# Evicting the first group's values on ScalarE in stage 1 of an attention and MLP kernel

### What does this kernel compute?

```python
# x: [4, 4096, 1024] float32; 16 heads of 64
x = x + attn(layernorm(x))     # below
x = x + ffn(layernorm(x))      # three blocks of two 4-bit linears with LoRA, layernorm, gelu

def attn(x):
    q = (x @ Wq.T + bq)        # split into heads
    k = (x @ Wk.T + bk)
    v = (x @ Wv.T + bv)
    q, k = rope(q), rope(k)
    scores = einsum("bhsd,bhed->bhse", q, k) / sqrt(64)
    out = einsum("bhse,bhed->bhsd", softmax(scores), v)
    return out @ Wo.T + bo
```

### What was edited?

The 16 evictions of values in stage 1 leave VectorE. ScalarE does them with an activation (Identity) from the same bank into the same tile. In turn k ScalarE evicts the V uses of turn k - 2, behind its copies to XT; those of the last turns come after the loop. They count a semaphore of their own, `v1_free`. TensorE waits for `v1_free` or `aux_free`, by the kind of the use that had the bank before; `freed(u)` gives both counts. All later waits on `aux_free` are 16 lower. The rest of the order on VectorE, the matmuls and their banks stay as they are.

```diff
--- before.py
+++ after.py
@@ -108,6 +108,8 @@
     return NUSE + [r for r, item in enumerate(REST) if item == ("O", i)][0]
 NFIRST = sum(len(f) for f in FIRST) + 8
 
+NV1 = 16
+
 
 def last_v_use(g):
 
@@ -178,6 +180,7 @@
 
         aux_full = sem("aux_full")
         aux_free = sem("aux_free")
+        v1_free = sem("v1_free")
         wqk_ld = sems("wqk_ld", 2)
         wv_ld = sems("wv_ld", 2)
         raw_done = sem("raw_done")
@@ -525,6 +528,12 @@
                     for item in AFTER[k]:
                         order.append((k, item[0], item[1]))
                 assert len(order) == NFIRST - 2
+
+                def freed(u):
+
+                    n = sum(kind == "V" for (k, kind, arg) in order[:u + 1])
+                    return n, u + 1 - n
+
 
                 def p1_pe(t):
                     t.wait_ge(c_mats, 16)
@@ -553,7 +562,10 @@
                             if u == 3:
                                 t.wait_ge(b1_mm, 3)
                             if u >= 4:
-                                t.wait_ge(aux_free, u - 3)
+                                if order[u - 4][1] == "V":
+                                    t.wait_ge(v1_free, freed(u - 4)[0])
+                                else:
+                                    t.wait_ge(aux_free, freed(u - 4)[1])
                             if kind == "N":
                                 if arg == 5:
                                     t.wait_ge(sqq_done, 1)
@@ -568,14 +580,21 @@
                             u += 1
                     t.wait_ge(mx_done, 1)
                     t.wait_ge(c_id, 16)
-                    t.wait_ge(aux_free, u)
+                    t.wait_ge(aux_free, u - NV1)
+                    t.wait_ge(v1_free, NV1)
                     bound_t(t, u)
                     u += 1
                     t.wait_ge(pm_done, 1)
-                    t.wait_ge(aux_free, u - 1)
+                    t.wait_ge(aux_free, u - 1 - NV1)
                     bound_b(t, u)
                     u += 1
                     assert u == NFIRST
+
+                def evict_v(s, arg, u):
+
+                    s.wait_ge(aux_full, u + 1)
+                    s.activation(vb[:, arg * 512:arg * 512 + 512], ybank(u), AF.Identity
+                                 ).then_inc(v1_free, 1)
 
                 def p1_act(s):
                     s.wait_ge(c_cols, 16)
@@ -602,6 +621,12 @@
                                 s.activation(XT3[:, :, g * 128:(g + 1) * 128],
                                              tbank(g).rearrange("p (c t) -> p c t", c=NCH),
                                              AF.Identity).then_inc(x_t, 1)
+                        for u, (ko, kind, arg) in enumerate(order):
+                            if kind == "V" and ko + 2 == k:
+                                evict_v(s, arg, u)
+                    for u, (ko, kind, arg) in enumerate(order):
+                        if kind == "V" and ko + 2 >= 18:
+                            evict_v(s, arg, u)
                     bound_bias(s, 0)
 
                 def p1_dve(v):
@@ -637,8 +662,8 @@
 
                     def evict(kind, arg, u):
                         if kind == "V":
-                            evict_proj(v, 0, kind, arg, u, ybank(u))
-                        elif kind == "N":
+                            return
+                        if kind == "N":
                             norm1_max(arg, u)
                         else:
                             r = RG[(kind, arg // 2)]
@@ -802,7 +827,7 @@
                     if k == 0:
                         t.wait_ge(exp_done, NS)
                     if k == 8:
-                        t.wait_ge(aux_free, NUSE + len(REST))
+                        t.wait_ge(aux_free, NUSE + len(REST) - NV1)
                     if k >= 2:
                         t.wait_ge(hT_done, k - 1)
                     for c in range(NCH):
...
```

More of the change, by code:

```diff
@@ L1074, in pv @@
                         if j % 256 == 0 and j > 0:
-                            t.wait_ge(aux_free, last_v_use(p // 2))
+                            t.wait_ge(aux_free, last_v_use(p // 2) - NV1)
                         v0 = ((p // 2) % 2) * 8192 + kt * 256 + (p % 2) * 128
```

### Where does the old version spend its time?

The page is one execution under the profiler, slowest core; times in us unless marked ns, Lnnn a source line. Parts: engine busy times, 40 slices in busy tenths (PEclk is TensorE's granted clock), DMA queues, the critical chain, the costliest instruction groups (busy, mean ns, idle before and its releaser), DMA issues.

```text
span 1662.2 us, 46320 instructions; the slowest of 8 cores (1650.8 to 1662.2 us)
## 1 busy us (share of the span) xinstructions
PE 1575.1 (95%) x18007; PEld 617.3 (37%) x18007; DVE 886.1 (53%) x1446; ACT 1420.9 (85%) x1457; POOL 189.7 (11%) x256
## 2 busy tenths in 40 slices
PE   3879999999999999999999999888999999999999
PEld 2542243333234334323422432222334445445444
DVE  5865746654665675367476546421448553353353
ACT  5759999999999999899999999999995676676670
POOL 0231000000000000000010000003411102003200
PEclk9989999999999999999999999999999999999999
DMA  9725214323431432333142233155227628329923
GB/s 269 237 59 112 68 47 100 93 65 76 97 78 47 100 89 57 72 84 94 41 111 69 57 84 84 32 173 207 75 75 180 126 75 144 87 76 184 228 71 152
DMA packets 75859, 173.38 MB, mean 104 GB/s; under 512 B 9600, under 2 KB 29440, under 8 KB 74624
## 3 DMA queue, kind: packets, MB, share of 16 engines
q1 hardware_dynamic: 48960, 113.53, 21.2%
q0 software_dynamic: 26688, 56.90, 20.6%
HBM read 146.54 MB, written 33.03 MB: 108 GB/s over the span
## 4 chain that ended last, share of the span: by engine, by line
PE 80%; ACT 5%; issue 2%; DVE 2%; DVEq 2%; DMA 1%; ACTq 0%; SPq 0%; POOL 0%; POOLq 0%
PE ps_m L1080 17%; PE ps_m L1063 17%; PE ps_x L291 17%; PE ps_m L892 10%; PE ps_m L922 10%; PE ps_m L1091 6%; ACT pp L1235 4%; PE ps_m L938 1%; PE ps_x L809 1%; DMA x2scr<-XT 1%; PE ps_x L286 1%; DVE wsum L1367 1%; DVEq L1349 1%; DVEq L1336 0%; ACTq L425 0%
## 5 line engine op out<-in xcount | busy, mean ns | idle before, releaser
L1235 ACT ACTIVATE pp<-ps_m,biasM 128x1024 bf16<-128x1024 f32 x1024 | 1093.4, 1122 | 33.8 <-PE ps_m L1066 30.0
L1063 PE MATMUL ps_m<-qb,kb 64*128 64x512 bf16 x1024 | 395.4, 386 | 23.0 <-ACT pp L1235 16.7
L1080 PE MATMUL ps_m<-pp,vb 128*32 128x512 bf16 x4096 | 398.9, 390 | 5.7 <-DVE oraw L1267 5.5
L1066 PE MATMUL ps_m<-qb,kb 64*128 64x512 bf16 x1024 | 397.4, 388 | 0.4 <-issue 0.4
L1063 PEld LDWEIGHTS ps_m<-qb,kb 64*128 64x128 bf16 x1024 | 94.5, 92 | 395.6 <-issue 395.5
L291 PE MATMUL ps_x<-XT,wqk 128*32 128x512 bf16 x2688 | 217.5, 383 | 4.5 <-DVE raw L326 4.5
L1091 PE MATMUL ps_m<-pp,mats 128*32 128x512 bf16 x2048 | 200.9, 380 | 3.8 <-issue 3.8
L1080 PEld LDWEIGHTS ps_m<-pp,vb 128*32 128x32 bf16 x4096 | 100.2, 93 | 225.2 <-issue 225.1
L892 PE MATMUL ps_m<-prep,vb 128*128 128x512 bf16 x768 | 171.0, 379 | 0.0
L326 DVE TENSOR_SCALAR raw<-ps_x,cols 128x512 bf16<-128x512 f32 x89 | 66.7, 750 | 158.4 <-PE ps_x L291 157.3
L1556 POOL DMA_DIRECT2D prep<-qwT_in x96 | 50.9, 531 | 826.6 <-DVE prep L1337 818.3
(11 more groups left out here) (146 smaller groups left out, 1684.0 us busy)
## 6 DMA issues: line engine op xcount, KB each, us to landing
prep<-sT_in SPq DMA_DIRECT2D x96, 256.0 KB
XT<-rows_in POOLq DMA_DIRECT2D x48, 512.0 KB, 8.2
xt<-x_in SPq DMA_DIRECT2D x32, 512.0 KB, 7.5
prep<-qwT_in POOLq DMA_DIRECT2D x96, 128.0 KB, 4.2
w_bf<-wout SPq DMA_DIRECT2D x48, 256.0 KB, 4.5
swb<-raw SPq DMA_DIRECT2D x168, 64.0 KB, 2.0
XT<-x_in SPq DMA_DIRECT2D x16, 512.0 KB, 7.1
x2scr<-XT SPq DMA_DIRECT2D x16, 512.0 KB, 3.2
```

The lines of the kernel that those rows point to most:

```text
L1063: t.matmul(ps_s[:, o0:o0 + 512], kb[0:64, k0:k0 + 128], qb_[0:64, q0:q0 + 512], start=True, stop=True, tile_position=(0, 0))
L1066: t.matmul(ps_s[:, o0 + 512:o0 + 1024], kb[64:128, k0:k0 + 128], qb_[64:128, q0:q0 + 512], start=True, stop=True, tile_position=(64, 0)).t ...
L1080: t.matmul(ps_o[32 * i:32 * i + 32, :], vb[:, v0 + 32 * i:v0 + 32 * i + 32], pp[:, h0:h0 + 512], start=(kt == 0), stop=(kt == 31), tile_po ...
L1235: s.activation(pp[:, (j % NPB) * 1024:(j % NPB) * 1024 + 1024], ps_s[:, (j % 2) * 1024:(j % 2) * 1024 + 1024], AF.Exp, bias=biasM[:, p % 2 ...
```

### How long did it take before?

| | before |
|---|---|
| median of 3 runs, us | 1662.9 (1658.41 to 1687.67) |
| profiled execution, us | 1663.7 |
| span of the slowest core (core 5), us | 1662.2 |
| spans of all cores, us | 1650.8 to 1662.2 |
| TensorE busy, share of the span | 95% |
| ScalarE busy | 85% |
| VectorE busy | 53% |
| stage 1, 60 to 85 us: busy of 25 us, TensorE / VectorE / ScalarE | 20.20 / 23.43 / 18.54 |
| stage 1, 85 to 95 us: busy of 10 us, TensorE / VectorE / ScalarE | 7.82 / 9.63 / 7.09 |

### What was expected?

The prediction took VectorE and ScalarE, handing work back and forth, to bound stage 1, and TensorE stage 2. Terms 0.3 - 1.4 - 0.2 = -1.3 us took 1662.9 to 1661.6 us; it predicted 1661.5 us, range 1655 to 1668 us.

### Did it help?

The kernel needs nearly the same time, 0.26% less.

The kernel takes 1656.3 us (median of 9 runs, 1653.7 us in the profiled execution); the ratio to the kernel before is 0.9974, with a 95% interval of 0.9964 to 0.9984. That is 4.3 us less (2.7 to 6.0), within the range and on the side that was forecast, but about three times the 1.3 us. Some runs of both kernels were disturbed, with a lower granted clock on one die or both; the ratio leaves them out, the median of 1656.3 us does not.

A forecast was written before the change was run, and what follows sets the result against it.

The forecast's parts named there:

- the side that was forecast: Whole kernel: slightly faster, 1661.5 us; within 2% has a chance of 0.97, faster by over 2% 0.01, slower 0.02.
- the 1.3 us: Whole forecast gain, all in stage 1: 0.3 - 1.4 - 0.2 = -1.3 us, so stage 2 starts that much earlier.
- The end of the stage: End of stage 1: 1.40 us wait for VectorE's square goes almost whole, 0.94 us eviction wait stays; terms -1.4 and -0.2 us.
- The turns up to the last tile: Stage 1 after the gapless turns: waits for VectorE shrink 0.6 us per turn, ScalarE gains 0.6 us of work.
- The 0.3 us: Stage 1: the last normalized tile comes 0.3 us later than before.
- 1.9 us more in the turns without a wait: ScalarE's three gapless turns, 46.86 to 60.74 us: ScalarE is the limit, so they grow by some 1.9 us.
- 0.8 us taken back: Same three turns: the 0.24 us wait and VectorE's earlier statistics take back about 0.8 us of the growth.
- The price of an eviction on ScalarE: Each of the 16 moved evictions: 681 ns on ScalarE, about 0.6 us in a chain, much as on VectorE.
- Stage 2: After stage 1: starts 1.3 us earlier and is otherwise the same work, with TensorE as its limit.
- The other side: Stage 1: ScalarE becomes the limit from the first values on, TensorE waits; up to 10 us more, 1672 us, within 2%.

### Why was the prediction right on the side and three times too small?

**The main cause.** VectorE's own work set the pace of stage 1, the first 118 us, and the change took 16 evictions of 0.6 us off it. From the eighth to the last pair's scale VectorE shows no wait before the change, only six gaps of 0.20 us in 46.33 us (core 6), so what left it there shortened the stage; at the end it waits for TensorE itself (2.72 us the longest, core 6), and less was gained. With all evictions on ScalarE but stand-ins of the same length on VectorE (statistics of 512 constant columns, which free nothing), the kernel took 1.0005 times the time before (0.9988 to 1.0021) instead of 0.9974, and the stage was no shorter than before. With only the counting of the banks changed it took 0.9995 times.

**The end of the stage: right.** The forecast was that the last sum of squares would lose its 1.40 us wait for VectorE, that the wait for the last eviction would stay, moved to ScalarE, and that both together bring 1.6 us. Measured: the 1.40 us wait is gone, the other went from 0.94 to 0.84 us, and from the last normalized pair to the table load of stage 2 the stage lost 1.5 us. With stand-ins on VectorE at the last six evictions alone, the 1.39 us wait was back and 1.4 us of this part were lost.

**The turns up to the last tile: the step that failed.** The forecast said that in each later turn the wait for VectorE shrinks by 0.6 us while ScalarE gains 0.6 us of work, so that the two cancel, and with the turns without a wait the last normalized tile comes 0.3 us later. It came 2.92 us earlier. The 0.3 us is not worked out either: its own terms, 1.9 us more in the turns without a wait and 0.8 us taken back, give 1.1 us. From the eighth pair's scale to the last normalized pair there are nine turns. Before they were 9 x 4.59 us of ScalarE's work and 9.6 us beyond it (9.0 us of that is shown as waits for VectorE), 50.9 us in all; after, 9 x 5.07 us and 2.4 us (2.1 us shown), 48.0 us. ScalarE's work grew by 4.3 us, and what lies beyond it fell by 7.2 us, far more than by one eviction per turn that had a wait. What VectorE saves in a turn in which ScalarE is the limit is not lost: VectorE works ahead (the tenth pair's statistics lay ready 0.41 us ahead of ScalarE's scale before the change, and 2.57 us after) and has its lead in the next turn that carries ropes (the rotation of keys and queries). That turn took ScalarE 7.48 us before (61.73 to 69.21 us, core 6), with 0.80 us of waiting for a shift and 1.92 us for the statistics, and 5.07 us after, with neither.

**Why the lead was not seen.** The prediction summed ScalarE's turns and the waits in them, one turn at a time, and had no sum of VectorE's work and no term for what VectorE saves in a turn without a wait. It had none for the long 128x2 shifts either (up to 1.47 us where others take 0.14). They were no wait for ScalarE: with GpSimd's squares cut from 1024 to 64 columns in the kernel before, every shift took 0.13 to 0.16 us and the stretch fell from 50.92 to 48.17 us. The sum that would have served is VectorE's own. On core 6 it spent 46.33 us from the eighth pair's scale to the last pair's before, and 42.92 us after. Eight evictions of 0.6 us leave it in that stretch, 4.8 us; the shifts that GpSimd holds up cost it 1.0 us more than before (4.3 us over their 0.14, against 3.3); one gap is 0.4 us longer; 4.8 - 1.0 - 0.4 is 3.4 us, as measured. One eviction on ScalarE, 0.48 us, lies between the last scale and the last normalized pair, and leaves 2.9 us.

**The price of an eviction on ScalarE.** 0.6 us was taken, 0.48 us measured. It matters little: with the evictions cut to 8 columns, 0.42 us less in each of nine turns, the last normalized pair came only 0.77 us earlier than after the change, so most of the added work lay in ScalarE's old waits.

**Stage 2.** That it takes the same time held: 1535.1 us before and 1534.6 us after, on the mean core. Single cores lie between 1531.6 and 1543.0 us, so the 0.5 us says nothing. That TensorE is its limit no run tested; it is busy for 95% of the whole span.

**The other side.** The fear that ScalarE becomes the limit from the first values on did not come true; its shown waits fell from 9.0 to 2.1 us and did not end. With so little left in nine turns, further work moved to it may soon lengthen the stage; this was not tried.

### What carries over to other kernels?

Where two engines hand work back and forth with several buffers between them, sum each engine's own work over the whole stretch rather than turn by turn: the engine that has no waits over the stretch sets the pace, and what it saves in a turn in which it is ahead is paid out in the next turn in which the other would have waited for it. To show that a move of work saves an engine's time, and not something that goes with it, put an instruction of the same length that does nothing back in its place; the gain must vanish.

### What did the runs show of the hardware?

VectorE's `scalar_tensor_tensor` on 128x2 float32, both inputs in SBUF, took 0.14 us alone, and 0.56 to 1.47 us when a GpSimd `tensor_tensor` that reads SBUF was under way: in seven such cases of the two kernels (core 6) it ended within 0.03 us of the end of the GpSimd instruction. The statistics of 128x512, with one input, showed their 0.68 us beside the same squares (from 55.43 us on core 6 before, beside the square from 55.21 to 57.12 us). The profile books this as busy time of VectorE and not as a wait. With the GpSimd instruction cut from 1.91 to 0.3 us, the long ones were gone. This agrees with the Trainium skill, SBUF — State Buffer, section "Who interferes with whom": a VectorE instruction with two SBUF inputs contends with a GpSimd instruction that reads SBUF, and one with a single SBUF input outside the two-port modes does not.

The same eviction (128x512 float32 from PSUM to bf16) took ScalarE 0.48 us from its start to the next instruction's start, and VectorE 0.60 us.
